# A decoder layer on one core: the expert gates move from VectorE to GpSimd, and the cross-attention part gets a new statement order

## The chip, the core and the metric

The kernel runs on one core of one Trainium2 chip. The time is the device time of one execution in microseconds, the median of several runs. A core has five engines that run side by side and are tied by semaphores only: TensorE (matmuls and transposes), VectorE, ScalarE, GpSimd and SyncE, which issues the plain transfers. GpSimd also issues the indirect ones, which gather rows of a table by an index. In the profile they are called PE (PEld for its weight loads), DVE, ACT, POOL and SP.

## The reference

One decoder layer for 128 sequences of 64 tokens with 128 features, in fp32. Three parts follow each other, each with a residual and a normalisation:

```
x = layernorm(x + self_attention(x))
x = layernorm(x + cross_attention(ctx, latents=x))
x = layernorm(x + peer_ffn(x))
```

The last part is the one that the change touches. For every token and each of 8 heads, one of 2,048 experts is chosen by two keys, and its score, cut off at zero, is the expert's gate:

```
sim = einsum('pbnhd,hkpd->pbnhk', q, keys)          # p: row key and column key
...
scores, pk = lax.top_k(all_scores, 1)               # best sum of a row score and a column score
gate = relu(scores)
hidden = x @ W_in.T + sum_h (x . A_in[h]) * gate[h] * B_in[h]
hidden = gelu(hidden)
out = hidden @ W_out.T + sum_h (hidden . A_out[h]) * gate[h] * B_out[h]
```

## The kernel before

The batch is worked off in 64 pairs of sequences (128 tokens, one per partition). Folded weights are made first, then all pairs go through self-attention, and their result X stays on chip. The second large block, cross_attention_and_experts, is the one shown below; it begins near 360 us of the span. Its work on one pair is spread over about seven steps of a software pipeline.

The order is written by hand for each engine. `steps(step)` calls `step(s)` for s from -10 to 73, and in it `s.at(d)` is the pair d further on; a statement whose pair isn't between 0 and 63 does nothing. Each engine works off its own list strictly in order, so a statement that waits holds up everything behind it on that engine. The engines' lists need not begin at the same point of a pair's work.

One pair's way through the block:

- SyncE loads kv_in; VectorE takes its moments (kv_moments, kv_moments_end), GpSimd makes the scales (kv_scales), ScalarE norms (kv_norm), GpSimd applies gain and bias (kv_affine, L1099 and L1102), TensorE turns it (inputs_turn, L813), ScalarE copies.
- Four times each, with u or c from 0 to 3: queries (L830) and q_copy, scores (L841, L846), tops on VectorE, exps on ScalarE, invert on VectorE, the scaling (on GpSimd for even u, on ScalarE for odd u), turn (L856) and turn_copy, values (L864) and z_copy. The scores use two PSUM banks, all other stages one.
- output (L873, 32 matmuls), out_moments and out_gain on VectorE (L1216, L1225). out_gain frees the bank that the next inputs_turn and queries write. Then out_scale on GpSimd (L1113 and L1116, twice a pair), bias_x, out_add, out_moments_2, out_aggregate_2 and out_norm on ScalarE (L955), which writes X. inputs_turn also turns this X (L817), which ScalarE copies to ex_t.
- Routing: similarities (L882) four times in one PSUM bank. For c of 0 and 1, row_best takes the maxima (best_x) and row_hits marks where they are; row_codes and row_codes_end make a row number of it. For c of 2 and 3, key_tops takes the maxima (best_y) and key_places finds them (L1303). route_1 makes the base of the index and gate_sum, route_2 the index and gate_all, route_3 the gates of the eight heads, route_4 the gate of the last expert, which is kept on chip and stands for all heads that chose it.
- gather: GpSimd issues eight indirect transfers (L1146) of 128 rows each, into one of two buffers.
- lins, lin_last, lin_gates, nine hidden_sums (L1381), gelu on ScalarE (L1031 to L1039, with two loads of activation tables), louts (L1392), expert_turn, act_copy, expert_out (L908), lout_last, resid_start, lout_gates, nine resid_sums (L1425), result_moments, result_aggregate, result_scale, result_norm, and the store.

VectorE's list begins with `louts(s.at(-5), (6, 7))`. In it route_3 and route_4 stand between the resid_sums of the step after route_2, and key_places(3), route_1 and route_2 of a pair stand behind lins of the pair ahead of it. best_x and best_y have one buffer, so row_best of a pair waits for gate_sum of the pair ahead.

## Time and profile before

| | us |
|---|---|
| median of three runs | 1832.81 (1832.33 to 1834.15) |
| the profiled execution | 1832.9 |
| its span, from the first instruction to the last | 1831.2 |
| TensorE matmuls busy | 1715.2 (94%) |
| VectorE busy | 1661.7 (91%) |
| ScalarE busy | 1553.3 (85%) |
| GpSimd busy | 1111.7 (61%) |

The rows quoted below come from this one profiled execution. Busy shares are averages over all stages. Durations of neighbouring instructions of one engine overlap by some tens of ns, so that the distance from one start to the next is shorter than a duration and is what an instruction costs its engine. What an engine waited for is inferred from semaphores.

### The profile page before, as it was taken

To read this page: it belongs to the slowest core of one execution; us is meant where nothing else is said; L and a number is where in the kernel's file an instruction comes from. 1 tells how busy PE (TensorE), PEld (TensorE's weight loads), DVE (VectorE), ACT (ScalarE), POOL (GpSimd) and SP (SyncE) were. 2 spreads that over 40 slices of the span, in tenths; PEclk is the share of its full clock that TensorE was granted. 3 is DMA by queue.
4 is the path that set the end of the run, shared out by engine and by line. 5 is a ranking of instruction groups with operands and counts; after the bars stand their busy time and mean duration, and the time that the engine had idled before them with its cause. 6 is when DMAs were issued, how large, how long until landed. Compare 5 with 4: busy or idle time off the path is not lost.

```text
span 1831.2 us, 51216 instructions
## 1 busy us (share of the span) xinstructions
PE 1715.2 (94%) x14762; PEld 1321.7 (72%) x14762; DVE 1661.7 (91%) x7271; ACT 1553.3 (85%) x4806; POOL 1111.7 (61%) x1883
## 2 busy tenths in 40 slices
PE   4999999689999999999999999999999999999961
PEld 3777777477777777777777777777777777777730
DVE  4888888625999999999999999999999999999997
ACT  2888888578999999999999999999999999999942
POOL 3122222225677777777777777777777777777663
PEclk9999999889999999999999999999999999999975
DMA  4222222100011111111111111111111111111000
GB/s 116 58 54 59 55 58 57 37 10 22 23 31 29 27 28 27 38 29 36 27 30 35 34 33 33 30 31 35 29 29 32 34 33 31 29 34 29 21 24 17
DMA packets 131561, 65.19 MB, mean 36 GB/s; under 512 B 75392, under 2 KB 122880, under 8 KB 131284
## 3 DMA queue, kind: packets, MB, share of 16 engines
q1 hardware_dynamic: 90324, 34.13, 7.3%
q0 software_dynamic: 40960, 27.78, 6.0%
q8 instruction: 123, 2.02, 0.5%
q14 instruction: 154, 1.26, 0.2%
HBM read 227.03 MB, written 4.19 MB: 126 GB/s over the span
## 4 chain that ended last, share of the span: by engine, by line
PE 57%; DVE 11%; ACT 5%; issue 4%; DMA 1%; SPq 1%; POOL 1%; DVEq 0%; ACTq 0%; POOLq 0%
PE bank L830 11%; PE bank L864 9%; PE bank L882 9%; PE bank L846 9%; PE bank L873 9%; PE bank L856 5%; DVE bank L1381 2%; DVE prod L1392 2%; PE bank L908 1%; DVE bank L1425 1%; DVE key_y L1303 1%; PE bank L813 1%; PE bank L841 1%; ACT xprobs L998 1%; PE bank L891 1%
## 5 line engine op out<-in xcount | busy, mean ns | idle before, releaser
L1146 POOL DMA_INDIRECT rows<-in_table,index x512 | 527.3, 1030 | 203.8 <-issue 138.9
L998 ACT ACTIVATE xprobs<-bank,ntop 128x128 f32<-128x128 f32 x1024 | 357.9, 362 | 0.0
L846 PEld LDWEIGHTS bank<-kv_t,xq_t 128*128 128x128 f32 x2048 | 249.7, 192 | 61.5 <-issue 60.6
L830 PEld LDWEIGHTS bank<-kv_t,fold_a 128*128 128x128 f32 x2048 | 251.1, 193 | 41.8 <-ACT kv_t L977 39.8
L882 PE MATMUL bank<-fold_g,ex_t 128*128 128x512 f32 x512 | 269.4, 608 | 10.7 <-DVE row_hit L1267 5.7
L830 PE MATMUL bank<-kv_t,fold_a 128*128 128x128 f32 x2048 | 276.8, 278 | 1.8 <-ACT xq_t L988 1.3
L846 PE MATMUL bank<-kv_t,xq_t 128*128 128x128 f32 x2048 | 271.4, 276 | 0.0
L864 PE MATMUL bank<-xprobs_t,kv 128*128 128x512 f32 x512 | 264.8, 599 | 0.0
L1381 DVE SCALAR_TENSOR_TENSOR bank<-rows,lin_g,bank 128x256 f32<-128x256 f32 x512 | 244.7, 478 | 0.4
L873 PE MATMUL bank<-fold_b,z_t 128*128 128x128 f32 x2048 | 239.2, 275 | 0.7 <-ACT z_t L1024 0.7
L873 PEld LDWEIGHTS bank<-fold_b,z_t 128*128 128x128 f32 x2048 | 233.7, 192 | 1.5 <-ACT z_t L1024 1.5
L998 ACT ACTIVATION_READ_ACCUMULATOR xprobs<-bank,ntop 128x1 f32 x1024 | 208.5, 204 | 0.0
L1392 DVE CUSTOM_DVE_ANT_0 prod<-act_h,rows 128x256 f32<-128x256 f32 x512 | 190.4, 418 | 2.6 <-ACT act_h L1035 0.2
L1184 DVE TENSOR_REDUCE ntop<-bank 128x4 f32<-128x512 f32 x256 | 173.1, 676 | 17.6 <-PE bank L846 17.5
L988 ACT ACTIVATE xq_t<-bank 128x512 f32<-128x512 f32 x256 | 149.8, 585 | 40.4 <-PE bank L830 40.4
L1425 DVE SCALAR_TENSOR_TENSOR bank<-rows,lout_g,bank 128x128 f32<-128x128 f32 x512 | 175.1, 342 | 0.3
L856 PEld LDWEIGHTS bank<-ident,xprobs 128*128 128x128 f32 x1024 | 124.0, 141 | 67.2 <-issue 35.4
L540 POOL TENSOR_TENSOR var_eps<-mv,eps_t 128x1 f32<-128x1 f32 x64 | 12.2, 191 | 261.9 <-DVE mv L600 261.9
L1134 POOL TENSOR_TENSOR xprobs<-xprobs,xinv 128x512 f32<-128x512 f32 x128 | 133.3, 1041 | 54.4 <-DVE xinv L1192 47.5
L1007 ACT ACTIVATE xprobs<-xprobs,xinv 128x128 f32<-128x128 f32 x512 | 161.9, 389 | 0.0
L1024 ACT ACTIVATE z_t<-bank 128x512 f32<-128x512 f32 x256 | 150.7, 589 | 5.5 <-PE bank L864 5.5
L856 PE MATMUL bank<-ident,xprobs 128*128 128x128 f32 x1024 | 153.8, 273 | 0.4 <-ACT xprobs L1007 0.4
(163 smaller groups left out, 3808.9 us busy)
## 6 DMA issues: line engine op xcount, KB each, us to landing
x_t<-in_xT SPq DMA_DIRECT2D x128, 64.0 KB, 2.0
rows<-in_table,index POOLq DMA_INDIRECT x512, 2.8
xqk_t<-in_xT SPq DMA_DIRECT2D x64, 64.0 KB, 2.7
x_row<-in_x SPq DMA_DIRECT2D x64, 64.0 KB, 2.3
kv_in<-in_ctx SPq DMA_DIRECT2D x128, 32.0 KB, 2.0
kv_in<-X SPq DMA_DIRECT2D x128, 32.0 KB, 1.9
result<-result SPq DMA_DIRECT2D x64, 64.0 KB, 1.5
factors<-in_wq_t SPq DMA_DIRECT2D x1, 512.0 KB, 4.8
```

Of the source, the lines that this page charges most:

```text
L830: last = nc.tensor.matmul(q_ps[:, h * P:(h + 1) * P], fold_a[:, 4 * c + h, :], x_tokens, start=True, stop=True)
L846: last = nc.tensor.matmul(ps[:, i, :], q_t[n.slot][:, b, h:h + 2, :].rearrange("p h q -> p (h q)"), kv_t[n.slot][:, b, :], start=False, st ...
L856: last = nc.tensor.transpose(turned_ps[:, i * P:(i + 1) * P], probs[u % 2][:, i, :], ident[:, :])
L864: nc.tensor.matmul(z_ps, kv[n.slot][:, u % 2, :], probs_t[u % 2][:, :], start=True, stop=True).then_inc(z_done, 1)
L873: last = nc.tensor.matmul(y_ps, z_t[n.slot][:, h, :, :].rearrange("p b q -> p (b q)"), fold_b[:, h, :], start=(h == 0), stop=(h == HEADS - 1))
L882: nc.tensor.matmul(sims_ps, x_t[n.slot][:, :], fold_g[:, 4 * c:4 * c + 4, :].rearrange("p h k -> p (h k)"), start=True, stop=True).then_in ...
L998: nc.scalar.activation(probs[u % 2][:, i, :], scores_ps[u % 2][:, i * P:(i + 1) * P], ACT.Exp, bias=ntop[u % 2][:, i:i + 1], accum_out=tot ...
L1146: nc.gpsimd.indirect_dma_start(out=rows[n.slot][:, h, :], out_offset=None, in_=table, in_offset=bass.IndirectOffsetOnAxis(ap=index[n.slot] ...
L1184: nc.vector.tensor_reduce(ntop[u % 2][:, :], scores_ps[u % 2].rearrange("p (i k) -> p i k", i=4), AX_X, ALU.max, negate=True).then_inc(top ...
L1381: nc.vector.scalar_tensor_tensor(hid_ps[:, 0:FFN], weights, lin_g[:, h:h + 1], hid_ps[:, 0:FFN], ALU.mult, ALU.add).then_inc(hidden_step, 1)
L1392: nc.vector.tensor_tensor_reduce(prod[:, h, :], act_h[:, :], rows[n.slot][:, h, A_OUT:A_OUT + FFN], 1.0, 0.0, ALU.mult, ALU.add, lout[:, h ...
L1425: nc.vector.scalar_tensor_tensor(e_resid[n.slot][:, :] if h == FH else out_ps[:, 0:DIM], weights, lout_g[:, h:h + 1], out_ps[:, 0:DIM], AL ...
```

## The change

The four small operations that made the gates on VectorE are taken out of route_1 and route_2, and route_3 and route_4 are removed. A new function gates on GpSimd makes the sum, the comparison of the index, the clamp, the product and the difference, five instructions; VectorE keeps one reduction, gate_last. best_x and best_y get two buffers each, and the semaphore waits follow. All four engines that compute get new lists. They begin at another point of the pair's work, and some statements have other neighbours; the work of each statement is otherwise the same.

```diff
-        best_x = sb("best_x", [P, FH])
-        best_y = sb("best_y", [P, FH])
+        best_x = [sb(f"best_x{p}", [P, FH]) for p in range(2)]
+        best_y = [sb(f"best_y{p}", [P, FH]) for p in range(2)]
...
@@ tensor
             def step(s):
+                turn(s.at(-2), 2)
+                queries(s.at(-1), 1)
+                values(s.at(-2), 1)
+                similarities(s.at(-4), 1)
+                scores(s.at(-1), 0)
+                queries(s.at(-1), 2)
+                similarities(s.at(-4), 2)
+                scores(s.at(-1), 1)
+                expert_hidden(s.at(-5))
+                expert_turn(s.at(-6))
+                turn(s.at(-2), 3)
+                values(s.at(-2), 2)
+                expert_out(s.at(-6))
+                similarities(s.at(-4), 3)
+                queries(s.at(-1), 3)
+                values(s.at(-2), 3)
+                scores(s.at(-1), 2)
+                turn(s.at(-1), 0)
+                output(s.at(-2))
+                scores(s.at(-1), 3)
+                turn(s.at(-1), 1)
                 inputs_turn(s, s.at(-3))
                 values(s.at(-1), 0)
                 queries(s, 0)
                 similarities(s.at(-3), 0)
-                turn(s.at(-1), 2)
...
@@ scalar
             def step(s):
+                q_copy(s.at(1), 0)
+                exps(s, 3)
+                q_copy(s.at(1), 1)
+                turn_copy(s, 2)
+                z_copy(s, 1)
+                scale(s, 3)
+                gelu(s.at(-4))
+                q_copy(s.at(1), 2)
+                act_copy(s.at(-4))
+                exps(s.at(1), 0)
+                turn_copy(s, 3)
+                z_copy(s, 2)
                 q_copy(s.at(1), 3)
                 kv_norm(s.at(2))
                 z_copy(s, 3)
                 exps(s.at(1), 1)
                 result_norm(s.at(-5))
-                out_norm(s.at(-1))
                 turn_copy(s.at(1), 0)
                 scale(s.at(1), 1)
                 exps(s.at(1), 2)
+                out_norm(s.at(-1))
                 inputs_copy(s.at(1), s.at(2), s.at(-1))
...
@@ gpsimd
+            def gates(n):
+                if not n.real():
+                    return
+                pool.wait_ge(tops_y_done, 2 * (n.t + 1))
+                wait(pool, gate_out_done, n.t)
+                nc.gpsimd.tensor_tensor(gate_sum[:, :], best_x[n.slot][:, :], best_y[n.slot][:, :], ALU.add).then_inc(gate_sum_done, 1)
+                wait(pool, lout_g_done, n.t - 1)
+                pool.wait_ge(index_done, n.t + 1)
+                nc.gpsimd.tensor_scalar(gate_in[:, :], index[n.slot][:, :], float(LAST) - 0.5, None,
+                                        ALU.is_le).then_inc(gate_in_done, 1)
+                pool.wait_ge(gate_sum_done, n.t + 1)
+                nc.gpsimd.tensor_scalar(gate_all[:, :], gate_sum[:, :], 0.0, None, ALU.max).then_inc(gate_all_done, 1)
+                pool.wait_ge(gate_in_done, n.t + 1)
+                pool.wait_ge(gate_all_done, n.t + 1)
+                nc.gpsimd.tensor_tensor(gate[n.slot][:, 0:FH], gate_in[:, :], gate_all[:, :], ALU.mult).then_inc(gate_picked, 1)
+                pool.wait_ge(gate_picked, n.t + 1)
+                wait(pool, gate_done, n.t)
+                nc.gpsimd.tensor_tensor(gate_out[:, :], gate_all[:, :], gate[n.slot][:, 0:FH],
+                                        ALU.subtract).then_inc(gate_out_done, 1)
...
             def step(s):
+                gates(s.at(-4))
+                kv_affine(s)
+                out_scale(s.at(-3), 1)
+                out_scale(s.at(-2), 0)
+                scale(s.at(-1), 2)
+                bias_x(s.at(-2))
+                gather(s.at(-4), (0, 1, 2))
+                gather(s.at(-4), (3, 4, 5))
+                gather(s.at(-4), (6, 7))
+                kv_scales(s.at(1))
                 scale(s, 0)
                 result_scale(s.at(-6))
-                out_scale(s.at(-2), 1)
-                kv_affine(s.at(1))
-                bias_x(s.at(-1))
-                out_scale(s.at(-1), 0)
-                scale(s, 2)
-                gather(s.at(-3), (3, 4, 5))
-                gather(s.at(-3), (0, 1, 2))
-                gather(s.at(-3), (6, 7))
-                kv_scales(s.at(2))
...
@@ vector
                 dve.wait_ge(sims_done, 4 * n.t + c + 1)
-                wait(dve, gate_sum_done, n.t)
-                nc.vector.tensor_reduce(best_x[:, 4 * c:4 * c + 4], sims_of(c), AX_X, ALU.max).then_inc(best_done, 1)
+                wait(dve, gate_sum_done, n.t - 1)
+                nc.vector.tensor_reduce(best_x[n.slot][:, 4 * c:4 * c + 4], sims_of(c), AX_X, ALU.max).then_inc(best_done, 1)
...
-                dve.wait_ge(tops_y_done, 2 * (n.t + 1))
-                nc.vector.tensor_tensor(gate_sum[:, :], best_x[:, :], best_y[:, :], ALU.add).then_inc(gate_sum_done, 1)
...
+                wait(dve, gate_picked, n.t - 1)
                 nc.vector.tensor_tensor(index[n.slot][:, :], row_base[:, :], key_y[:, :, 0], ALU.add).then_inc(index_done, 1)
-                dve.wait_ge(gate_sum_done, n.t + 1)
-                wait(dve, gate_done, 2 * n.t)
-                nc.vector.tensor_scalar(gate_all[:, :], gate_sum[:, :], 0.0, None, ALU.max).then_inc(gate_all_done, 1)
...
+            def gate_last(n):
+                if not n.real():
+                    return
+                dve.wait_ge(gate_out_done, n.t + 1)
                 wait(dve, lout_g_done, n.t - 1)
...
+                nc.vector.tensor_reduce(gate[n.slot][:, FH:EXP], gate_out[:, :], AX_X, ALU.add).then_inc(gate_done, 1)
```

VectorE's new list, read down the columns (h, r and l stand for hidden_sum, resid_sum and louts):

```
louts 6,7 (-5)         route_2 (-3)          out_moments (-1)    h3 (-4)                 row_hits 1 (-2)
result_aggregate (-6)  r1 (-5)               r4 (-5)             kv_moments (2)          tops 0 (1)
lout_last (-5)         gate_last (-4)        out_gain (-1)       row_best 0 (-2)         h8 (-4)
invert 0               r2 (-5)               h0 (-4)             h4 (-4)                 row_codes (-2)
tops 1                 lins 0,1,2 (-4)       invert 2            invert 3                result_moments (-5)
key_tops 3 (-3)        invert 1              r5 (-5)             row_hits 0 (-2)         row_codes_end (-2)
resid_start (-5)       lins 3,4 (-4)         tops 3              r7 (-5)                 l0,1 (-4)
lout_gates (-5)        tops 2                h1 (-4)             h5 (-4)                 key_tops 2 (-2)
key_places 3 (-3)      lins 5,6,7 (-4)       r6 (-5)             out_moments_2 (-1)      l2,3 (-4)
r0 (-5)                lin_last (-4)         h2 (-4)             kv_moments_end (2)      key_places 2 (-2)
out_aggregate_2 (-2)   r3 (-5)               out_add (-1)        r8 (-5), h6 (-4)        route_1 (-2)
                       lin_gates (-4)                            row_best 1 (-2), h7     l4,5 (-4)
```

## Rows read from the trace of the kernel before

**Rows 1.** Busy time by stretch: the middle of the run, the end.

```profile
core 0: us, PE busy (x) PEld busy (x) DVE busy (x) ACT busy (x) POOL busy (x), PEclk, DMA share, GB/s
...
900.00:1300.00 400.00, 398.24 (x2641) 310.70 (x2640) 396.42 (x1961) 369.52 (x1204) 298.31 (x465) 1.00 0.12 32
1760.00:1832.00 72.00, 23.15 (x45) 9.96 (x45) 56.67 (x274) 17.07 (x32) 29.23 (x41) 0.53 0.07 19
```

**Rows 2.** The chain that ended last: start us, us, what.

```profile
455.85 3.57 PE bank L873 x32
...
1710.45 3.57 PE bank L873 x32
```

**Rows 3.** TensorE in order of time: start us, us, line, operation, tiles.

```profile
1001.71 1.02 PE L864 MATMUL bank<-xprobs_t,kv 128*128 128x512 f32 x2
1002.57 1.12 PE L830 MATMUL bank<-kv_t,fold_a 128*128 128x128 f32 x8
...
1004.82 1.06 PE L830 MATMUL bank<-kv_t,fold_a 128*128 128x128 f32 x8
...
1006.57 1.02 PE L882 MATMUL bank<-fold_g,ex_t 128*128 128x512 f32 x2
...
1022.35 0.60 PE L856 MATMUL bank<-ident,xprobs 128*128 128x128 f32 x4
1022.85 0.41 PE L813 MATMUL bank<-ident,kv 128*128 128x128 f32 x2
1023.10 0.27 PE L817 MATMUL bank<-ident,X 128*128 128x128 f32 x1
1023.21 1.02 PE L864 MATMUL bank<-xprobs_t,kv 128*128 128x512 f32 x2
```

**Rows 4.** What VectorE waited for, 500 to 1700: us in total, times, longest.

```profile
DVE kv_stats L1200 <- DMA kv_in<-X: 2.5, 6, 0.6
```

**Rows 5.** VectorE and ScalarE in order of time, the same pair.

```profile
1007.76 0.67 DVE L1259 TENSOR_REDUCE best_x<-bank 128x4 f32<-128x512 f32 x1
...
1015.18 0.16 DVE L1333 SCALAR_TENSOR_TENSOR gate<-index,gate_all 128x8 f32<-128x8 uint32 x1
1015.26 0.17 DVE L1192 RECIPROCAL xinv<-xtotal 128x4 f32<-128x4 f32 x1
...
1016.50 0.16 DVE L1342 SCALAR_TENSOR_TENSOR gate_out<-index,gate_all 128x8 f32<-128x8 uint32 x1
...
1016.63 0.36 DVE L1425 SCALAR_TENSOR_TENSOR bank<-rows,lout_g,bank 128x128 f32<-128x128 f32 x1
...
1020.18 0.27 DVE L1286 TENSOR_REDUCE row_code<-row_rev 128x8 f32<-128x128 f32 x1
...
1022.35 0.35 DVE L1225 SCALAR_TENSOR_TENSOR o_row<-bank,o_mv,gb 128x128 f32<-128x128 f32 x1
...
1008.42 0.36 ACT L1035 ACTIVATE act_h<-bank 128x256 f32<-128x256 f32 x1
...
1018.94 0.49 ACT L955 ACTIVATE X<-o_resid,o_shift,o_rstd 128x128 f32<-128x128 f32 x1
```

**Rows 6.** Groups of GpSimd, 900 to 1300: busy, mean ns, idle before, releaser.

```profile
L1146 POOL DMA_INDIRECT rows<-in_table,index x149 | 153.6, 1031 | 56.7 <-issue 40.6 <-DVE index L1322 16.1
...
L1116 POOL TENSOR_TENSOR o_rstd<-o_eps,mhalf 128x1 f32<-128x1 f32 x37 | 20.3, 550 | 2.9
...
L1113 POOL TENSOR_TENSOR o_eps<-o_mv,eps_t 128x1 f32<-128x1 f32 x37 | 7.1, 192 | 27.6 <-DVE o_mv L1223 27.6
```

**Rows 7.** GpSimd and VectorE in order of time: kv, and the drain.

```profile
1019.68 0.73 POOL L1102 TENSOR_TENSOR kv<-kv,kv_gb 128x256 f32<-128x256 f32 x1
...
1796.34 1.11 POOL L1146 DMA_INDIRECT rows<-in_table,index  x1 [7.02 <-DVE index L1322]
...
1789.16 0.69 DVE L1293 TENSOR_REDUCE best_y<-bank 128x4 f32<-128x512 f32 x1 [0.43 <-PE bank L882]
...
1795.89 0.17 DVE L1322 TENSOR_TENSOR index<-row_base,key_y 128x8 uint32<-128x8 f32 x1
```

135 lines of the change are left out of this document (47 added, 88 removed).

## The prediction, made before the changed kernel was run

> **What bounds the kernel now.** I began with the busy times by stretch. In 400 us from the middle of the run TensorE is busy 398.2 and VectorE 396.4 us, ScalarE 369.5 and GpSimd 298.3 [rows 1]. Two engines are full at once, so a list of waits says little. The question is which of the two would stop last if the other were quicker. The end, 1760 to 1832, is another regime: no engine is full, TensorE's granted clock there is 0.53, and the order of the statements sets the time.
>
> Then the chain that ended last, read for one mark per pair: the 32 matmuls of the output projection (L873). They start at 455.85 and, 58 pairs later, at 1710.45 [rows 2], which is 21.63 us a pair. About 59 pairs run at this pace. The rest of the span, fill and drain, is some 555 us.
>
> Then one pair on TensorE [rows 3]. From one values matmul (L864, 1001.71) to the same of the next pair (1023.21) it is 21.50 us, so an undisturbed pair takes 21.50 and the mean has 0.13 on top. Inside it, the matmuls of queries 0 (1002.57) last 1.12 us where those of queries 1 (1004.82) last 1.06, a wait of 0.06 for their weights. From the start of the last turn (1022.35) to L813 (1022.85) it is 0.50 us, 0.06 more than from a turn to its successor elsewhere in the pair, and about 0.06 more are spread over the rest. TensorE's own work is therefore some 21.32 to 21.35 us a pair.
>
> Last, VectorE in the same pair. Its instructions follow each other without a gap, with start-to-start times shorter than the durations, since they overlap. In 1,200 us its only wait of size is for the kv_in transfer, 2.5 us in six times [rows 4]. So VectorE's own work is the 21.50: it is the bound by about 0.15 us, TensorE the next one.
>
> **The change, part by part.**
>
> *Four VectorE instructions become one.* Removed are the sum (L1314), the clamp (L1325), the gate (L1333) and the last gate (L1342, with its accumulator read). They last about 0.16 us each, but what counts is how long they hold the queue: the gate 0.08 us (1015.18 to 1015.26), the last gate 0.13 (1016.50 to 1016.63) [rows 5], sum and clamp as the gate, 0.08 and 0.07. Together 0.36 us a pair, half of what the durations sum to. Added is a reduction of 8 elements (gate_last). No row has it; below it is bounded by 0.07 (the small operations above), above by 0.27 (the reduction of 128 elements, L1286). I take 0.07, as it has 8 elements [rows 5]. Net: 0.29 us, VectorE 21.50 to 21.21.
>
> *Five GpSimd instructions.* No row shows them on that engine. Below, the smallest GpSimd operation takes 0.192 us (L1113) [rows 6]; above, a power takes 0.550. Each but one waits for the one before it, which I estimate at 0.08. So 1.0 to 3.1 us a pair; I take 1.25, since an add, a clamp, a compare and a product are nearest to L1113. GpSimd has the time: in the middle it waits 1.5 us a pair for o_mv (27.6 us over 18.5 pairs) and 0.9 for the index [rows 6]. The index wait goes, since the index is now made early in VectorE's step, a whole step ahead of its use. But the gates stand ahead of kv_affine and of the second out_scale, and wait for the index. Of what is queued behind, kv was ready at 1020.41, 2.4 us before L813 reads it at 1022.85 [rows 3, 7]; X was normed by ScalarE at 1019.43, 3.7 us before L817 at 1023.10 [rows 3, 5]. Now out_scale(1) comes after kv_affine (1.5 us) and the gates (1.25), and out_norm stands behind exps(2) in ScalarE's order; that eats about 3.2 of the 3.7 us, and 0.5 is left. At 1.25 us the gates cost nothing.
>
> The Trainium skill ("GPSIMD Engine Reference", section 4.1, engine selection) advises VectorE for elementwise work and calls GpSimd about two times slower for operations with two inputs. By that, two times the 0.16 us of the gate, the estimate would be 1.6 us for five, within the bounds above, and the sum would stay the same with less of the 0.5 us left.
>
> *Two buffers for the maxima.* The maxima of pair n no longer wait for the sum of pair n-1, only for that of n-2. The wait was not visible before and costs nothing. It pays for the sum's move to another engine.
>
> *The order.* Counted out, each engine keeps every statement, at the same distance in pairs, and the body only begins elsewhere; what matters are the neighbours. I followed the loop that ties VectorE and TensorE. From L813 (1022.85, one period earlier 1001.35) TensorE needs to the end of similarities 1 (L882, 1006.57 + 1.02 = 1007.59) 6.24 us. VectorE then goes from row_best(1) (1007.76) to the end of out_gain (L1225, 1022.35 + 0.35 = 1022.70) in 14.94 us, and L813 follows 0.15 later [rows 3, 5]. In the new order this stretch of VectorE loses one resid_sum (0.25), one hidden_sum (0.38) and the two gates (0.21), and gains two hidden_sums (0.75), route_1 without its sum (0.05), the index (0.08) and gate_last (0.07): plus 0.11, 15.05 us. The loop is 6.24 + 15.05 + 0.15 = 21.44 us. It, not VectorE's sum of 21.21, is what the new kernel meets first, and it lies 0.1 above TensorE's own work. Two places are tight. The gelu on ScalarE (L1035, 1008.42) [rows 5] stands behind one z_copy and a scale more (1.65 us), but hidden_sum 8 ends 2.2 us later too; louts(0) then waits 0 to 0.15 us, inside the same loop. And queries 3 now stand next but one ahead of scores 2, so q_copy(3) has 0.1 us left.
>
> *Hiccups.* Of the 0.13 us above 21.50, the kv_in wait (2.5 us over 56 pairs, 0.045) [rows 4] goes: kv_moments moves behind four hidden_sums, about 2.6 us later against the transfer. Of the rest I leave 0.04. Forecast pace 21.48, that is 0.15 less, times 59: 8.9 us.
>
> *The drain.* Before, the last pair's index stands behind lins of the pair ahead, which wait for its gather. The last key_tops start at 1789.16, the index comes only at 1795.89, and the gather begins at 1796.34 after GpSimd waited 7.02 us [rows 7]. Now key_places follow at once: 0.60 + 0.30 + 1.08 + about 0.4 us after 1789.16, index at 1791.5, plus 0.45 and the gates 1.25, gather at 1793.2: 3.1 us earlier. The three resid_sums that now lie in the hidden chain of the last pair give back up to 0.6, the same step's slightly shorter work gives 0.9. Sum 3.4, with bounds 1 and 5. In the fill TensorE is bound by itself and nothing changes there.
>
> **Sum.** 8.9 + 3.4 = 12.3 us, from the profiled execution's 1832.9 us (span 1831.2 and 1.7 around it), which is the median of the runs (1832.81) within 0.1: 1820.5 us.
>
> **Rivals.** (A) The forecast, pace 21.44 to 21.52: 1820.5, own range 1816 to 1825, chance 0.48.
>
> (B) The loop has room that my reading of starts doesn't show, and TensorE's own work sets the pace: 21.34, times 59 is 17 us, with 4 of the drain, 1811.5. For it: VectorE's sum is 21.21. Against: the 15.05 are counted, not guessed. Chance 0.18.
>
> (C) The relief is eaten by small waits in the tight places (q_copy(3) to scores 2, act_copy to the expert output, gelu to louts), 0.1 to 0.15 us a pair. Pace 21.6, only the drain is left: 1828, from 1825 to 1835. For it: many handovers with less than 0.2 us left. Chance 0.20.
>
> (D) Slower: GpSimd's gates are dearer than 1.8 us (0.5 above the value taken), out_norm is late for L817, and TensorE stands once a pair for the excess. With 2.2 us in all, 0.4 a pair, less the 0.1 of the loop's distance: a pace of 21.8, plus 10 us, less the drain: 1840; at the upper bound of 3.1 us, 1.2 more a pair, 1890. For it: the gates wait for an index and hold two chains behind them. Against: the smallest GpSimd operations, 0.192. Chance 0.14.
>
> The change can hardly fail to do what it says; that VectorE isn't relieved at all is within C.
>
> **Numbers.** This kernel's measurement tells about 0.2%, 3.7 us, from no change, that is 1829.1 to 1836.5. A and B are faster, C is faster in 0.13 of its 0.20, same in 0.06, slower in 0.01; D slower in 0.12, same in 0.02. Faster 0.79, same 0.08, slower 0.13. The range has to leave out 0.2: D's tail (0.12) above and 0.05 below B. 1809 to 1832.
>
> **What would show it.** Right: L873 to L873 of 21.44 to 21.5 us; VectorE idle 0.2 to 0.3 us a pair, waiting for TensorE; no wait of kv_stats; GpSimd's o_mv wait still there, shorter, gates near 1.25 us; the last gather near 3 us earlier against the last out_moments. Wrong: L817 waiting for ScalarE's X (D); TensorE waits before L841 or L908 (C); a pace under 21.4 (B). The prediction falls first by the loop, if a handover in it costs 0.1 us more or less than I read.

## The result, and the profile after

Five runs each on one chip: the changed kernel takes 1825.86 us in the median (1825.14 to 1827.29), the kernel before 1833.85 (1832.33 to 1834.41). The ratio is 0.996, 95% interval 0.9945 to 0.9974: 8.0 us faster, where 12.3 were forecast. The profiled execution took 1827.29 us, its span 1825.5; the kernel before had 1832.9 and 1831.2, so the two traces have 5.6 to 5.7 us between them to explain.

Busy time by stretch, changed kernel; the columns are those of [rows 1].

```profile
core 0: us, PE busy (x) PEld busy (x) DVE busy (x) ACT busy (x) POOL busy (x), PEclk, DMA share, GB/s
900.00:1300.00 400.00, 399.38 (x2657) 311.34 (x2656) 397.17 (x1901) 369.75 (x1206) 324.55 (x559) 1.00 0.13 32
1755.00:1825.00 70.00, 22.58 (x46) 10.16 (x45) 57.84 (x269) 17.95 (x34) 32.07 (x52) 0.58 0.08 20
```

GpSimd has 26.2 us more work in 400 us, 1.4 a pair. VectorE, which lost work, is as busy as before: the busy share counts durations that overlap, and it hides waits of 0.1 us.

The chain that ended last, changed kernel, the output projection (L877, L873 before): start us, us, what.

```profile
457.19 3.57 PE bank L877 x32
...
1708.27 3.57 PE bank L877 x32
```

58 pairs in 1251.08 us are 21.57 a pair, against 21.63 [rows 2]. I then took the start of this projection from TensorE's timeline for each of 59 successive pairs. The sum splits in three:

- Steady state: 59 pairs at 21.629 before and at 21.571 now, 3.4 us less.
- Drain: from the projection of the last pair but one to the end of the span 99.4 us before, 95.8 now, 3.6 us less.
- Fill: in this execution the same mark comes 1.3 us later than before (457.02 after 455.68). Three kernels of this study with the same order have it at 454.6 to 455.8 (z1, y1, x2), so it is not the order's doing. How much of it the other executions have, no trace shows; their medians are 8.0 us apart.

The single intervals are more telling than their mean. Before, 27 of 59 are 21.49 to 21.51 us and 32 lie above 21.6. Now 51 are below 21.6, nearly all 21.50 to 21.55. **The undisturbed pair takes 21.50 in both kernels**; what changed is how many pairs are disturbed. The excess over 21.50 is 7.6 us in 59 pairs before, 4.2 now.

What VectorE waited for, 456 to 1731, kernel before, then changed kernel: us in total, times, longest.

```profile
DVE kv_stats L1200 <- DMA kv_in<-X: 2.5, 6, 0.6
DVE key_y L1303 <- issue: 1.7, 7, 0.3
```
```profile
DVE xinv L1218 <- ACT xprobs L1002: 1.2, 1, 1.2
DVE best_x L1285 <- PE bank L886: 0.9, 2, 0.5
```

The kv_in wait is gone, as forecast, and the 1.7 us ahead of key_y too. Two more gaps of the kernel before are not in this list: row_codes in six pairs, and result_aggregate in seven, begin 0.17 us later than elsewhere. The largest part of the rest is no wait at all. It is an instruction of 8 or 9 elements that lasts 0.3 to 0.7 us. Timeline of VectorE and GpSimd in one long pair of the kernel before:

```profile
1059.50 0.70 DVE L1342 SCALAR_TENSOR_TENSOR gate_out<-index,gate_all 128x8 f32<-128x8 uint32 x1
...
1059.13 1.04 POOL L1134 TENSOR_TENSOR xprobs<-xprobs,xinv 128x512 f32<-128x512 f32 x1
```

And of the changed kernel, a long pair and an ordinary one:

```profile
1059.32 0.73 DVE L1419 TENSOR_TENSOR lout_g<-lout,gate 128x9 f32<-128x9 f32 x1
...
1058.99 1.04 POOL L1138 TENSOR_TENSOR xprobs<-xprobs,xinv 128x512 f32<-128x512 f32 x1
...
1037.79 0.17 DVE L1419 TENSOR_TENSOR lout_g<-lout,gate 128x9 f32<-128x9 f32 x1
...
1036.82 1.04 POOL L1138 TENSOR_TENSOR xprobs<-xprobs,xinv 128x512 f32<-128x512 f32 x1
```

In each long case VectorE's instruction begins inside GpSimd's product of 1.04 us and ends with it (1059.50 + 0.70 = 1060.20 against 1060.17; 1059.32 + 0.73 = 1060.05 against 1060.03). In the ordinary pair it begins 0.07 us before the product's end and lasts 0.17. Before, nine of the 59 pairs have such a long last gate (0.42 to 0.70), 3.3 us in all; now six have a long lout_gates (0.33 to 0.73), 2.7 us. All fifteen end 0.02 to 0.03 us after the product.

What a disturbance costs the pair is less than what VectorE loses, since some of it is made up: VectorE stands 0.70 us for kv_in in one pair, and the pair is 0.54 longer. Counted by pairs, of the 7.6 us before, the nine with a long gate have 3.6 (four of them have the kv_in wait too), the two with the kv_in wait alone 0.9, the seven with the pause ahead of key_y 1.5, and twelve with one of the small gaps 1.6. Of the 4.2 us now, the six with a long lout_gates have 3.1.

GpSimd's groups of the new work in the changed kernel, 900 to 1300; the columns are those of [rows 6].

```profile
L1152 POOL TENSOR_SCALAR gate_in<-index 128x8 f32<-128x8 uint32 x19 | 4.8, 253 | 7.9 <-DVE index L1348 7.9
...
L1149 POOL TENSOR_TENSOR gate_sum<-best_x,best_y 128x8 f32<-128x8 f32 x19 | 3.9, 203 | 0.0
```

**Why the ordinary pair kept its 21.50.** There is a loop once a pair that goes through three engines: TensorE's turn of the inputs (L817, L813 before) to queries 1; ScalarE from q_copy 1 to the end of gelu; VectorE from louts 0 to the end of out_gain, which frees the bank for the turn. ScalarE in the changed kernel, from q_copy 1 on, and VectorE's first louts and its out_gain:

```profile
1027.17 0.60 ACT L992 ACTIVATE xq_t<-bank 128x512 f32<-128x512 f32 x1 [0.19 <-PE bank L834]
1027.66 0.59 ACT L1020 ACTIVATE xprobs_t<-bank 128x512 f32<-128x512 f32 x1
1028.14 0.60 ACT L1028 ACTIVATE z_t<-bank 128x512 f32<-128x512 f32 x1
1028.62 1.28 ACT L1011 ACTIVATE xprobs<-xprobs,xinv 128x128 f32<-128x128 f32 x4
1029.91 1.28 ACT L1035 ACT_TABLE_LOAD   x1
1031.20 0.20 ACT L1035 ACTIVATE spare<-ones_row 1x2 f32<-1x2 f32 x1
1031.32 0.36 ACT L1039 ACTIVATE act_h<-bank 128x256 f32<-128x256 f32 x1
...
1031.70 0.42 DVE L1403 CUSTOM_DVE_ANT_0 prod<-act_h,rows 128x256 f32<-128x256 f32 x1
...
1043.59 0.35 DVE L1251 SCALAR_TENSOR_TENSOR o_row<-bank,o_mv,gb 128x128 f32<-128x128 f32 x1
```

The same stretch of the kernel before has two entries less, the z_copy and the scale:

```profile
1005.91 0.60 ACT L988 ACTIVATE xq_t<-bank 128x512 f32<-128x512 f32 x1 [0.19 <-PE bank L830]
1006.41 0.59 ACT L1016 ACTIVATE xprobs_t<-bank 128x512 f32<-128x512 f32 x1
1007.02 1.28 ACT L1031 ACT_TABLE_LOAD   x1
...
1008.81 0.42 DVE L1392 CUSTOM_DVE_ANT_0 prod<-act_h,rows 128x256 f32<-128x256 f32 x1
```

Read from one turn to the next for a pair near 1150 us, with the same rows of other kernels of this study (us):

| kernel | turn to q_copy 1 | q_copy 1 to gelu's end | to louts | louts to out_gain's end | to turn | sum |
|---|---|---|---|---|---|---|
| before | 4.56 | 2.87 | 0.02 | 13.90 | 0.15 | 21.50 |
| changed | 4.53 | 4.51 | 0.03 | 12.24 | 0.19 | 21.50 |
| x1, places early | 4.56 | 4.51 | 0.03 | 12.37 | 0.15 | 21.62 |
| x2, thin hidden | 4.54 | 4.50 | 0.03 | 12.24 | 0.19 | 21.50 |
| x3, old order, gates on GpSimd | 4.56 | 2.87 | 0.03 | 14.37 | 0.15 | 21.98 |
| x4, new order, gates on VectorE | 4.57 | 4.50 | 0.03 | 13.12 | 0.15 | 22.37 |
| y1, changed, no table loads (a short pair) | 4.54 | 4.34 | 0.09 | 12.27 | 0.15 | 21.38 |
| y2, before, no table loads (a short pair) | 4.56 | 2.10 | 0.67 | 13.88 | 0.15 | 21.37 |
| y3, gelu and exps moved | 4.56 | 4.34 | 0.09 | 13.91 | 0.14 | 23.04 |
| z1, lout_gates late | 4.56 | 4.51 | 0.03 | 12.36 | 0.14 | 21.60 |
| z3, before, gate earlier | 4.56 | 2.87 | 0.03 | 14.16 | 0.15 | 21.77 |
| y5, more on GpSimd | 5.40 | 4.51 | 0.03 | 12.45 | 0.15 | 22.54 |

(The rows of x3 and y5 are longer pairs; their ordinary ones are 21.74 and 22.37.)

The change took 1.66 us out of VectorE's part and put 1.64 into ScalarE's. Out of VectorE's part went tops 0 (0.63), a hidden_sum (0.38), a resid_sum (0.29), row_codes and row_codes_end (0.40) and the two gates (0.21), start to start; into it came route_1, the index and gate_last (0.25). Nothing ties this sum to ScalarE's 1.64: that the two cancel is chance.

In the changed kernel out_gain ends 0.19 us before the turn instead of 0.15, and the turn follows its predecessor on TensorE (L860) after 0.44 us, where it was 0.50 before [rows 3]: out_gain no longer releases it. TensorE is held elsewhere, at similarities 3 (L886), which need the bank that key_places 2 reads. The last entry of key_places 2, then expert_out and similarities 3 on TensorE:

```profile
1164.45 0.30 DVE L1329 FIND_INDEX8 key_y<-best_y,bank 128x8 uint32<-128x128 f32 x1
...
1164.29 0.61 PE L912 MATMUL bank<-out_w,act_t 128*128 128x130 f32 x4
1164.89 1.10 PE L886 MATMUL bank<-fold_g,ex_t 128*128 128x512 f32 x2
```

Similarities 3 start 0.15 us after key_places 2 in pair after pair, and 0.60 us after expert_out, where it is 0.45 in x1, in which key_places 2 stands earlier. key_places 2 stand behind the first four louts, and so behind the same gelu. The changed kernel has two loops, then, that share the way from the turn over q_copy 1 and gelu to louts: the one over out_gain, which with a handover of 0.15 would close at 21.46, and the one over key_places 2 and similarities 3, which closes at 21.50.

### The profile page after: what moved, and what is told of

It reads as the page before. It is cut to its first block, busy times and chain, and to the rows that moved or that the text cites. A ratio compares the mean times of both kernels' runs of the same rounds, so it can differ in the third digit from the quotient of the medians.

```text
span 1825.5 us, 51587 instructions
## 1 busy us (share of the span) xinstructions
PE 1713.0 (94%) x14762; PEld 1318.7 (72%) x14762; DVE 1657.6 (91%) x7015; ACT 1550.9 (85%) x4806; POOL 1199.2 (66%) x2203
## 4 chain that ended last, share of the span: by engine, by line
PE 69%; DVE 6%; issue 3%; ACT 1%; POOL 0%; DMA 0%; SPq 0%; DVEq 0%; POOLq 0%; ACTq 0%
PE bank L834 12%; PE bank L886 12%; PE bank L850 11%; PE bank L877 11%; PE bank L868 11%; PE bank L860 5%; PE bank L912 1%; PE bank L845 1%; PE bank L895 1%; PE bank L817 1%; DVE bank L1436 1%; DVE bank L1392 1%; DVE key_y L1329 1%; PE bank L903 1%; DVE prod L1403 1%
## 5 line engine op out<-in xcount | busy, mean ns | idle before, releaser
L834 PEld LDWEIGHTS bank<-kv_t,fold_a 128*128 128x128 f32 x2048 | 256.4, 193 | 71.7 <-ACT kv_t L981 39.6
L886 PE MATMUL bank<-fold_g,ex_t 128*128 128x512 f32 x512 | 272.2, 614 | 9.4 <-DVE row_hit L1293 8.2
L877 PE MATMUL bank<-fold_b,z_t 128*128 128x128 f32 x2048 | 239.3, 275 | 0.7 <-ACT z_t L1028 0.7
L877 PEld LDWEIGHTS bank<-fold_b,z_t 128*128 128x128 f32 x2048 | 233.7, 192 | 1.5 <-ACT z_t L1028 1.5
L1002 ACT ACTIVATION_READ_ACCUMULATOR xprobs<-bank,ntop 128x1 f32 x1024 | 215.5, 210 | 0.0
L860 PE MATMUL bank<-ident,xprobs 128*128 128x128 f32 x1024 | 153.7, 273 | 0.4 <-ACT xprobs L1011 0.4
L1020 ACT ACTIVATE xprobs_t<-bank 128x512 f32<-128x512 f32 x256 | 152.5, 596 | 1.0 <-PE bank L860 1.0
```

What stands on the lines that cost most here:

```text
L834: last = nc.tensor.matmul(q_ps[:, h * P:(h + 1) * P], fold_a[:, 4 * c + h, :], x_tokens, start=True, stop=True)
L860: last = nc.tensor.transpose(turned_ps[:, i * P:(i + 1) * P], probs[u % 2][:, i, :], ident[:, :])
L877: last = nc.tensor.matmul(y_ps, z_t[n.slot][:, h, :, :].rearrange("p b q -> p (b q)"), fold_b[:, h, :], start=(h == 0), stop=(h == HEADS - 1))
L886: nc.tensor.matmul(sims_ps, x_t[n.slot][:, :], fold_g[:, 4 * c:4 * c + 4, :].rearrange("p h k -> p (h k)"), start=True, stop=True).then_in ...
L1002: nc.scalar.activation(probs[u % 2][:, i, :], scores_ps[u % 2][:, i * P:(i + 1) * P], ACT.Exp, bias=ntop[u % 2][:, i:i + 1], accum_out=tot ...
```

## The experiments

Each was timed several times beside the kernel before; those of one group (x, then y1 to y4, then z and y5) shared a chip. Where a ratio stands it is to the kernel before. "Pace" is the mean of 59 intervals between output projections in the trace.

### x1_places_early

```diff
                 louts(s.at(-4), (0, 1))
                 key_tops(s.at(-2), 2)
+                key_places(s.at(-2), 2)
                 louts(s.at(-4), (2, 3))
-                key_places(s.at(-2), 2)
```

> The changed kernel with key_places(2) directly behind key_tops(2), ahead of louts(2,3). Handover theory: an ordinary pair lasts 21.50 us because similarities 3 wait for key_places(2) (TensorE needs 15.35 us from similarities 3 to the end of similarities 1, VectorE 5.96 from row_best(1) to the end of key_places(2), handovers 0.2). This edit shortens the loop by 0.69 us, so similarities 3 wait no more, and the ordinary pair falls to what the next loop allows, the one over out_gain, 21.42 to 21.48: 1 to 5 us less than the changed kernel in all. Rival 1, TensorE's own work is 21.50: no pair gets shorter, 0 us. Rival 2, VectorE is still full: no change either, as its work stays the same.

Measured: 1832.09 us (1831.69 to 1833.22), 0.9995 (0.9986 to 1.0004), pace 21.67; slower than the changed kernel by some 6 us instead of faster. The theory's loop was shortened: similarities 3 no longer wait for key_places 2. The table has the reason for the longer pair: VectorE's part of the loop over out_gain is 12.37 instead of 12.24. From the start of key_tops to what follows it is 0.72 us here and 0.60 there: key_places reads what key_tops has just written, and with nothing between them VectorE stands for the difference. The pair pays it in full, 21.62.

### x2_thin_hidden

```diff
-                weights = rows[n.slot][:, h, B_IN:B_IN + FFN] if h < FH else last_row[:, B_IN:B_IN + FFN]
-                nc.vector.scalar_tensor_tensor(hid_ps[:, 0:FFN], weights, lin_g[:, h:h + 1], hid_ps[:, 0:FFN],
+                weights = rows[n.slot][:, h, B_IN:B_IN + 32] if h < FH else last_row[:, B_IN:B_IN + 32]
+                nc.vector.scalar_tensor_tensor(hid_ps[:, 0:32], weights, lin_g[:, h:h + 1], hid_ps[:, 0:32],
```

> The changed kernel in which the nine hidden_sums of a pair add only 32 of the 256 columns, so part of the expert output is left out; VectorE gets about 2 us a pair less to do, TensorE's matmuls stay as they are. Handover theory: every wait of TensorE for VectorE ends, and the ordinary pair lasts 21.30 to 21.36 us: 9 to 13 us less over the steady part, plus some 4 us in the drain, where VectorE sets the time. TensorE theory: 21.50 stays, only the drain is shorter, 3 to 5 us in all. Rival of ScalarE: its order (gelu behind z_copy and a scale) holds TensorE at L912 and keeps about 0.06 us a pair.

Measured: 1820.62 us (1819.76 to 1821.66), 0.9935 (0.9922 to 0.9949). The ordinary pair is 21.50 to the hundredth, the pace 21.56 (changed kernel 21.57); the gain lies in the drain, 90.2 us instead of 95.8. So VectorE can lose 2 us a pair and the pair does not care. The hidden sums lie between out_gain and louts, the one stretch of VectorE's list that is outside the loop. VectorE's own sum is not the bound of the changed kernel. Hidden_sums 7 and 8 also lie in the prediction's loop, from row_best(1) to out_gain, and shortening them gave nothing either. By its number the run fits the theory that TensorE's own work is 21.50; the pairs of 21.38 in y1, with the same matmuls, exclude that.

### x3_old_lists_gates_pool

```diff
-                route_3(s.at(-4))
...
-                route_4(s.at(-4))
...
+                gate_last(s.at(-4))
                 lin_gates(s.at(-4))
...
                 out_scale(s.at(-2), 1)
+                gates(s.at(-4))
                 kv_affine(s.at(1))
```

> The change without its new statement order: the lists of the kernel before, gates on GpSimd (between out_scale(1) and kv_affine), two buffers, gate_last just ahead of lin_gates. If the 21.50 us of the kernel before were VectorE's own work, as I read it, the relief of 0.29 us brings the ordinary pair to 21.3 to 21.4 and the total 6 to 14 us under the kernel before, with no gain in the drain. If an ordinary pair before was set by TensorE and its handovers, the gain is 0 to 4 us. If GpSimd's gates hold up kv_affine or gate_last, it is slower than the kernel before by 5 us or more.

Measured: 1846.79 us (1846.55 to 1847.85), 1.0077 (1.0063 to 1.0091), pace 21.86, ordinary pair 21.74. The gates' move in the old order, with gate_last at this place, costs 13 us. The ordinary pair is 0.24 longer, and in the pair of the table, a longer one, VectorE's part is 0.47 longer, although it lost two gates. No instruction is held in the ordinary pair; the loss is in what stands next to what:

```profile
1153.19 0.74 DVE L1436 SCALAR_TENSOR_TENSOR bank<-rows,lout_g,bank 128x128 f32<-128x128 f32 x2
...
1157.32 0.15 DVE L1355 TENSOR_REDUCE gate<-gate_out 128x1 f32<-128x8 f32 x1
1157.56 0.17 DVE L1382 TENSOR_TENSOR lin_g<-bank,gate 128x9 f32<-128x9 f32 x1
```

gate_last takes 0.24 us to the start of lin_gates, which reads its result, where the prediction had 0.07 (it is 0.13 in the changed kernel, with a resid_sum behind it). And with the last gate gone from between them, resid_sums 2 and 3, which add to the same bank, follow each other directly: 0.38 us from start to start instead of 0.26. These two are more than the 0.20 that the gates gave back; smaller differences of the same kind make up the rest.

### x4_new_lists_gates_vector

```diff
                 resid_sum(s.at(-5), 1)
-                gate_last(s.at(-4))
+                route_3(s.at(-4))
                 resid_sum(s.at(-5), 2)
+                route_4(s.at(-4))
                 lins(s.at(-4), (0, 1, 2))
+                clamp(s.at(-3))
...
-                gates(s.at(-4))
                 kv_affine(s)
```

> The change without the move to GpSimd: the new lists, but sum, clamp and both gates on VectorE as four instructions (the sum behind the index, the clamp behind the first lins). VectorE has 0.29 us a pair more to do than in the changed kernel. If the loops over TensorE bind at 21.50 and VectorE's own sum is 21.2, it still fits into 21.50, yet nothing is left: 0 to 4 us slower than the changed kernel, more pairs above 21.50. If the four instructions lie in the loop over out_gain, 21.42 + 0.29 = 21.7 us a pair, it is 10 to 14 us slower. The drain keeps its gain of some 3 to 4 us.

Measured: 1875.41 us (1874.54 to 1876.83), 1.0234 (1.022 to 1.0248), pace 22.41: 50 us slower than the changed kernel, far above the expectation. All of it is in VectorE's part, 13.12 instead of 12.24, and the gates' own 0.3 us are the smaller share. VectorE and GpSimd there:

```profile
1171.93 0.45 DVE L1326 TENSOR_TENSOR index<-row_base,key_y 128x8 uint32<-128x8 f32 x1
...
1172.63 0.54 DVE L1345 SCALAR_TENSOR_TENSOR gate<-index,gate_all 128x8 f32<-128x8 uint32 x1
...
1171.62 0.73 POOL L1103 TENSOR_TENSOR kv<-kv_hat,kv_gb 128x256 f32<-128x256 f32 x1
1172.42 0.73 POOL L1106 TENSOR_TENSOR kv<-kv,kv_gb 128x256 f32<-128x256 f32 x1
```

The index ends at 1172.38 and the gate at 1173.17, 0.03 and 0.02 us after GpSimd's two passes of kv_affine (1172.35, 1173.15). Both are 0.3 to 0.4 us longer than elsewhere, in every pair. In the changed kernel GpSimd is at its gates at that moment, and the index lasts 0.14. So this order needs the gates on GpSimd: there they also keep kv_affine away from VectorE's index. Whether kv_affine at another place would have done as well, no run shows.

### y1_after_no_tables and y2_before_no_tables

```diff
-                    nc.scalar.activation(spare[:, :], spare_in[:, :], ACT.Gelu).then_inc(table_back, 1)
+                    nc.scalar.activation(spare[:, :], spare_in[:, :], ACT.Copy).then_inc(table_back, 1)
...
-                    nc.scalar.activation(act_h[:, :], hid_ps[:, 0:FFN], ACT.Gelu).then_inc(gelu_done, 1)
+                    nc.scalar.activation(act_h[:, :], hid_ps[:, 0:FFN], ACT.Copy).then_inc(gelu_done, 1)
...
-                    nc.scalar.activation(spare[:, :], spare_in[:, :], ACT.Exp).then_inc(table_back, 1)
+                    nc.scalar.activation(spare[:, :], spare_in[:, :], ACT.Copy).then_inc(table_back, 1)
```

> The changed kernel, in which ScalarE's gelu is a copy and the two small activations around it are copies too, so that no function table is loaded in the pairs (two loads of 1.28 us each a pair go; the activation of the experts is left out). Theory (three loops through ScalarE close at 21.50 us: gelu to out_gain, gelu to the bank of similarities, and ScalarE's own list from q_copy 1 to turn_copy 3): all three become 1.3 to 2.6 us shorter and TensorE's own work is what is left, an ordinary pair takes 21.30 to 21.36 instead of 21.50, and the time falls by 8 to 13 us against the changed kernel, to 1813 to 1818. Rival (the loop of the prediction, which runs through TensorE and VectorE alone, or TensorE's own work being 21.50): the ordinary pair stays 21.50, and the time falls by no more than 2 us, in the drain.

> The kernel before with the same edit (no table loads in the pairs). Theory (the same loops through ScalarE closed before the change as well, and VectorE only looked full): the ordinary pair falls from 21.50 to 21.3 to 21.4, 6 to 12 us less than the kernel before, about 1822 to 1827. Rival (the prediction's reading, VectorE's own work is 21.50 us a pair and is the bound of the kernel before): the pair stays 21.50 and the time within 2 us of 1833.

Measured: y1 1821.55 us (1820.76 to 1826.94), 0.9941 (0.9928 to 0.9955); y2 1825.6 us (1824.76 to 1826.33), 0.9964 (0.995 to 0.9977). The time of y2 lies in its expectation; y1 gained 4 us where the theory gave 8 to 13. Neither ordinary pair stays at 21.50.

In y1 ScalarE waits for what the prediction expected, hidden_sum 8:

```profile
ACT act_h L1039 <- DVE bank L1392: 22.0, 19, 1.2
```

That is 1.16 us in each of the 19 pairs from 900 to 1300, of the 1.28 that a load takes: the load made the loops only 0.12 us longer, and without it the pair is 21.38. In y2 gelu is ready before VectorE comes to louts: from the start of row_hits to that of louts it is 0.12 us there and 0.25 in the kernel before, so in the kernel before VectorE waited 0.12 us a pair for gelu. But y2's ordinary pair is 21.46, and here is why, with a shorter pair below it:

```profile
1013.17 0.31 DVE L1342 SCALAR_TENSOR_TENSOR gate_out<-index,gate_all 128x8 f32<-128x8 uint32 x1
...
1012.42 1.04 POOL L1134 TENSOR_TENSOR xprobs<-xprobs,xinv 128x512 f32<-128x512 f32 x1
...
1034.64 0.18 DVE L1342 SCALAR_TENSOR_TENSOR gate_out<-index,gate_all 128x8 f32<-128x8 uint32 x1
```

The last gate is 0.31 us long in the ordinary pair and ends with GpSimd's product (1013.48 and 1013.46). In five otherwise ordinary pairs it lasts 0.18 to 0.19, and these take 21.37. So VectorE's own work in the kernel before is at most 21.37, where the prediction had 21.50.

y1 shows two kinds of pairs, 21.38 to 21.41 and, in most, 21.63. (The trace is of its slowest execution, 1826.94; the other four took 1820.8 to 1822.2 and probably have fewer of the long ones.) The difference is one instruction, in these two pairs of y1:

```profile
496.69 0.15 DVE L1419 TENSOR_TENSOR lout_g<-lout,gate 128x9 f32<-128x9 f32 x1
...
647.27 0.44 DVE L1419 TENSOR_TENSOR lout_g<-lout,gate 128x9 f32<-128x9 f32 x1
...
646.64 1.04 POOL L1138 TENSOR_TENSOR xprobs<-xprobs,xinv 128x512 f32<-128x512 f32 x1
```

This was the point at which I took the long instructions seriously, and the next experiments follow from it.

### y3_both_early

```diff
+                gelu(s.at(-4))
                 scale(s, 3)
-                gelu(s.at(-4))
...
-                exps(s.at(1), 0)
                 turn_copy(s, 3)
                 z_copy(s, 2)
+                exps(s.at(1), 0)
...
-                invert(s, 0)
                 tops(s, 1)
+                invert(s, 0)
```

> The changed kernel, all work kept, with three statements moved: ScalarE's gelu ahead of scale 3 (1.28 us off the two loops through gelu, of which perhaps 0.7 can be had until hidden_sum 8 is late), ScalarE's exps 0 behind turn_copy 3 and z_copy 2 (1.3 us off ScalarE's own loop), and VectorE's invert 0 behind tops 1. Theory (three loops of equal length): all are shorter now and TensorE's own 21.32 to 21.36 sets the pace, 8 to 11 us faster than the changed kernel, 1815 to 1818. Rival (TensorE and VectorE alone set 21.50): within 1 us of the changed kernel; if exps 0 is now late for scores 2, 2 to 10 us slower.

Measured: 1917.2 us (1916.83 to 1919.38), 1.0464 (1.045 to 1.0478), pace 23.08. Both the theory, that three loops of the same length could be shortened with these moves, and its rival (at most 10 us slower) missed by 80 us or more. What TensorE and ScalarE wait for there, 900 to 1300:

```profile
PE bank L860 <- ACT xprobs L1011: 22.0, 17, 1.3
ACT act_h L1039 <- DVE bank L1392: 14.8, 17, 0.9
```

Gelu now reaches the head of ScalarE's queue before the last hidden_sum is done, waits 0.9 us a pair, and scale 3 stands behind it, for which TensorE's turn 3 waits 1.3. A statement that waits may not stand ahead of one that TensorE needs. This run says nothing against the loop in the table, but it doesn't support three equal loops either; of that theory I keep the two over gelu, to out_gain and to similarities 3.

### y4_last_index_early

```diff
+                if s.t == PAIRS + 2:
+                    row_codes(s.at(-3))
+                    row_codes_end(s.at(-3))
+                    key_places(s.at(-3), 3)
+                    route_1(s.at(-3))
+                    route_2(s.at(-3))
                 lins(s.at(-4), (0, 1, 2))
```

(In that one step the five stand only here, not in their old places.)

> The kernel before, in which only for the last pair the row codes, key_places, base and index stand ahead of the lins of the pair before it. Theory (the drain's share of the change is the last gather that no longer waits behind those lins, as predicted): 3 to 4 us faster than the kernel before, the last gather's index 3 us nearer to the last key_tops, steady pace unchanged. Rival (the drain is shorter because of the gates or the order elsewhere): within 1 us of the kernel before.

Measured: 1831.17 us (1830.05 to 1833.36), 0.9995 (0.9986 to 1.0004), not clear of no change and less than the 3 to 4 us expected; in the trace the drain is 98.3 us instead of 99.4. The index, the wait of GpSimd and the last gather of y4, then index, first gather of the last pair and key_tops of the changed kernel:

```profile
1793.19 0.17 DVE L1322 TENSOR_TENSOR index<-row_base,key_y 128x8 uint32<-128x8 f32 x1
...
1795.33 1.11 POOL L1146 DMA_INDIRECT rows<-in_table,index  x1 [5.46 <-DVE bank L1425]
```
```profile
1786.01 0.68 DVE L1319 TENSOR_REDUCE best_y<-bank 128x4 f32<-128x512 f32 x1
...
1788.19 0.17 DVE L1348 TENSOR_TENSOR index<-row_base,key_y 128x8 uint32<-128x8 f32 x1
...
1790.39 1.16 POOL L1171 DMA_INDIRECT rows<-in_table,index  x1 [0.56 <-issue]
```

The index is 2.7 us earlier than before [rows 7], but the gather only 1.0, because it now waits for a resid_sum: the old order gathers heads 3 to 5 first, and their buffers are free after resid_sum 5 of two pairs ago, which stands behind the lins. The changed kernel gathers heads 0 to 2 first, which need only resid_sum 2, ahead of the lins. From the last key_tops to the first gather it is 7.18 us before, 5.6 in y4 and 4.38 in the changed kernel. From the first gather to the end of the span it is 34.8 us before and in y4 and 35.1 in the changed kernel, so the drain hangs on when that gather begins. The traces of x3 and x4 say that the gain belongs to the new lists and not to the gates' engine: the drain is 100.6 us with the old lists and the gates on GpSimd, 96.4 with the new lists and the gates on VectorE. That it takes both, the early index and the new order of the gathers, is read from the waits; the gathers' order alone was not run.

### z1_lout_gates_late and z2_late_no_tables

```diff
-                lout_gates(s.at(-5))
                 key_places(s.at(-3), 3)
-                resid_sum(s.at(-5), 0)
+                lout_gates(s.at(-5))
                 out_aggregate_2(s.at(-2))
+                resid_sum(s.at(-5), 0)
```

> The changed kernel with two places of VectorE's list changed: lout_gates (both operands in SBUF) behind key_places 3 and out_aggregate_2 ahead of resid_sum 0, about 1.1 us later against GpSimd's product of xprobs. Theory (VectorE and GpSimd hold a common access to SBUF one at a time, and the pairs above 21.50 are those where lout_gates, or in the kernel before the last gate, falls into that product and lasts 0.33 to 0.73 instead of 0.16 us): lout_gates lasts 0.15 to 0.2 in every pair, the seven long pairs fall back to 21.50 to 21.55, and the time is 2 to 4 us under the changed kernel, 1822 to 1824. Rival (the long durations come from instruction fetch or from something else at that point of the list): another instruction takes over the length, time within 1 us of the changed kernel.

> The same move, and no table loads in the pairs (ScalarE's gelu and the two activations around it are copies; the experts' activation is left out). Theory (21.50 is set by loops through ScalarE and its table loads; without them 21.38 to 21.41 comes next, and what raised most pairs of that kernel to 21.63 was lout_gates, 0.40 us long inside GpSimd's product): all pairs at 21.32 to 21.42, the time 7 to 11 us under the changed kernel, 1815 to 1819. Rival (21.63 there is VectorE's or GpSimd's own length): most pairs stay near 21.6, the time at 1820 to 1823.

Measured: z1 1829.85 us (1828.58 to 1831.97), 0.9984 (0.9974 to 0.9993), pace 21.62; z2 1824.33 us (1822.76 to 1825.49), 0.9954 (0.994 to 0.9967), pace 21.53. The long lout_gates is gone in both, at most 0.176 us in 55 pairs of z1 and 0.158 in z2, as the theory has it. The time is not: VectorE's part is 12.36 instead of 12.24, and every pair pays 0.10. By the starts 0.03 of it stand ahead of resid_sum 0, which now reads what lout_gates wrote with one small instruction between them, and 0.07 ahead of resid_sum 1, which adds to the bank that resid_sum 0 wrote and also has one between them instead of two. That is more than the six long pairs were worth. In z2 another small instruction, row_base, lasts 0.33 us (0.15 in x2) beside the last gather. The mechanism passed, its price came back elsewhere; both times missed their expectations.

### z3_before_gate_earlier

```diff
+                route_4(s.at(-4))
                 resid_sum(s.at(-5), 2)
-                route_4(s.at(-4))
```

> The kernel before with one swap: the last gate (route_4, both operands in SBUF) one place earlier, ahead of resid_sum 2 instead of behind it, 0.26 us earlier against GpSimd's product of xprobs, which in the ordinary pair ends 0.05 us before the gate does. Theory (common access): the gate now lasts 0.40 instead of 0.16 us in the ordinary pair, VectorE has no room, and the pace rises by 0.15 to 0.3 us: 9 to 18 us slower than the kernel before. Rival (no such access): the same work in the same stretch, within 1 us of the kernel before.

Measured: 1849.25 us (1848.84 to 1850.99), 1.0091 (1.0075 to 1.0106): 17 us slower for one swap of neighbours, inside the range expected. VectorE and GpSimd, an ordinary pair:

```profile
1175.83 0.39 DVE L1342 SCALAR_TENSOR_TENSOR gate_out<-index,gate_all 128x8 f32<-128x8 uint32 x1
...
1175.16 1.04 POOL L1134 TENSOR_TENSOR xprobs<-xprobs,xinv 128x512 f32<-128x512 f32 x1 [0.17 <-DVE xinv L1192]
```

The gate lasts 0.39 in the median of 54 pairs (0.16 before) and ends with the product, at 1176.22 and 1176.20. The ordinary pair goes from 21.50 to 21.77, the pace from 21.63 to 21.91. One swap shows both: the two engines exclude each other here, and the loop has no room.

### y5_more_pool

```diff
+                for k in range(5):
+                    wait(pool, gate_spared, 5 * n.t + k)
+                    nc.gpsimd.tensor_scalar(gate_spare[k][:, :], rev_row[:, 0:FH], 0.0, None,
+                                            ALU.max).then_inc(gate_spared, 1)
                 wait(pool, gate_out_done, n.t)
```

> The changed kernel with five more operations of 8 elements ahead of the gates on GpSimd (unused results; about 1.7 us a pair, since the added clamps last 0.24 each with 0.1 to the next). Theory (GpSimd waits only 0.6 us a pair in the changed kernel, 0.4 for the index and 0.2 for o_mv): the added work beyond that comes out, 0.9 to 1.3 us a pair, 50 to 80 us slower than the changed kernel. The prediction's reading (0.5 us of room behind the gates, then one for one): about 1.2 a pair, 70 us. Rival (the gather has room of its own, and GpSimd's idle time is larger than its waits show): within 5 us of the changed kernel.

Measured: 1874.44 us (1873.91 to 1875.81), 1.0228 (1.0214 to 1.0242), pace 22.39, 49 us over the changed kernel. GpSimd's added work, and the wait at the end of it:

```profile
1148.66 1.51 POOL L1152 TENSOR_SCALAR gate_spare<-rev_row 128x8 f32<-128x8 f32 x5
```
```profile
PE bank L823 <- ACT X L961: 11.8, 18, 0.9
```

The five take 1.48 us (1148.66 to 1150.14); the pace rises by 0.82, so GpSimd had 0.66 left. It waits for the index and for o_mv no more, and out_norm is late for TensorE's turn of X, the very place of rival D.

## Why the prediction was right where it was, and where it failed

**The direction, the range and the drain** held. The drain was forecast at 3.4 and measured 3.6 us, with the last gather 2.8 us nearer to key_tops (forecast 3.1). One cause was missing in it: in the trace of y4 the early index alone gives 1.0, the rest needs the new lists. The measured 1825.86 lies just above the forecast's own range (A, 1816 to 1825) and inside that of rival C.

**GpSimd** held. The forecast took 1.25 us for the gates, with 0.08 between one and the next for which it had no row; the busy time rose by 1.4 a pair, and in y5 it is 0.09 from one to the next. The forecast 0.5 us of room is 0.66 by y5, and in the changed kernel the turn of X doesn't wait. Rival D is real, 0.66 us away.

**The kv_in wait** went as forecast, kv_stats has none now. Its 2.5 us were taken at full price, and the pairs felt less (0.54 for 0.70).

**The step that failed is the loop**, "6.24 + 15.05 + 0.15 = 21.44", as the thing that the new kernel meets first. Its terms came out nearly as forecast: 6.22 us on TensorE and 15.06 on VectorE, with a handover of 0.04 to row_best(1) that the sum left out. But it is not the loop that binds. The same sum for the kernel before is 6.24 + 14.94 + 0.15 = 21.33 and doesn't reach its 21.50, since row_best(1) stood 0.17 us behind similarities 1; that was the sign. In both kernels the loop that binds comes into VectorE at louts, through ScalarE's gelu. The prediction saw that gelu stands 1.65 us later in ScalarE's list, let hidden_sum 8, 2.2 us later, cover it, and put the wait of louts, "0 to 0.15 us", "inside the same loop". By y1 this nearly came true: the way over hidden_sum 8 closes at 21.38. But gelu did not wait for hidden_sum 8; it waited for ScalarE, which came from q_copy 1 and so from TensorE, 0.12 us later, and TensorE then waited in similarities 3 for what stands behind louts. ScalarE's 1.64 us are in that way in full, and only because VectorE's part happened to lose 1.66 did the pair stay at 21.50. Forecast 0.06 us a pair times 59, 3.5 us: measured 0.

**The reading that VectorE's own work is 21.50** was off by 0.13 or more (at most 21.37 by y2; it waited 0.12 us a pair for gelu), and the conclusion drawn from it, that 0.29 us less VectorE work gives room, did not matter: x2 took 2 us away for nothing.

**The hiccups** were sized at 0.13 a pair falling to 0.04, 5.3 us; they fell to 0.07, 3.4 us. They are the whole steady gain. Pairs without a held instruction had 4.0 us of the excess and have 1.1, as the kv_in wait, the pause ahead of key_y and the small gaps went; of these the forecast named the first, and left the others as a rest. Pairs with a held one had 3.6 and have 3.1. That kind, VectorE held by GpSimd's product, was in the trace of before (L1342, 0.70 us beside a usual 0.16) and I had averaged over it. The Trainium skill ("SBUF — State Buffer", section "SBUF: two separate sides") says that VectorE and GpSimd share one pair of ports as an exclusive lock, which a VectorE operation with two inputs in SBUF takes for its whole length. The runs agree for GpSimd's products and for the passes of kv_affine: the last gate, lout_gates, index and gate, all with two inputs in SBUF, end 0.02 to 0.03 us after GpSimd's pass (z3, x4, and the long pairs of both kernels). They don't agree for GpSimd's powers, as shown below.

Rival C (the relief is eaten, only the drain is left) came nearest to what happened in the ordinary pair, and gelu to louts was on its list of tight places. Rival B (21.34) was excluded by the same loop; with it relieved, y1 still takes 21.38. So the direction was right and the drain was right for the most part in its cause, while in the steady part one term gave nothing and the other about two thirds: that the total came out at two thirds of the forecast is partly luck.

## What to carry to other kernels

Where several engines are near full, follow each loop through every engine that it crosses, a short visit to ScalarE too. Close its sum on the kernel before first: a loop that doesn't reach the measured period there isn't the one that binds. Then price a new order by what it adds to and takes from that loop; work outside it is free to remove and brings nothing. Look at the intervals between one mark per iteration before their mean: the ordinary iteration and the disturbed ones have different causes. And when moving work between VectorE and GpSimd, lay the two timelines side by side: a small VectorE instruction that ends exactly with a GpSimd pass is being held, and its neighbours in the list decide what that costs (17 us for one swap, 50 us where the gates stayed on VectorE and kv_affine moved up beside them).

## What the hardware showed that I had not expected

- A held VectorE instruction has no wait in the profile. Its duration grows, from 0.16 to 0.73 us in the two kernels and to 0.96 in z3, and it counts as busy. The busy share of VectorE is 99% while it stands.
- GpSimd's indirect gathers seem to do it too: row_base, an operation of 8 elements with one input, lasts 0.33 us in the median of z2 and 0.15 in x2. In y1 it ends at 515.35 (0.33 us long), the gather beside it at 515.37. I didn't take the gather away to prove it.
- GpSimd's powers do not: in the kernel before the gate (L1333) starts at 1058.17, inside a power that runs from 1058.10 to 1058.84, and lasts 0.17 us; lout_gates, also with two inputs in SBUF, lies wholly inside a power in pair after pair there (474.13 to 474.28 in one of 473.76 to 474.49). By the rule cited above from the Trainium skill the power should have held them to its end; here it does not, and the measurement decides.
- Long pairs come in both kernels 14 pairs apart (near 757, 1060, 1362 and 1665 us), whatever the order. I don't know why.
